# First stages of an attention and feed-forward layer in another order: first slice in two loads, units of the maxima between the keys' stages, values one by one

### What does this kernel compute?

```python
x = x + attn(layernorm(x))
x = x + ffn(layernorm(x))

def attn(x):
    q = x @ q_w.T + q_b
    xd = conv1d(x, conv_w, stride=2, padding=1, per_channel) + conv_b
    k = xd @ k_w.T + k_b
    v = xd @ v_w.T + v_b
    att = softmax(q @ k.T / sqrt(16))        # 16 heads, 4096 x 2048 each
    return (att @ v) @ out_w.T + out_b

def ffn(x):
    h = bitlinear(x, w_fc) + gate * (x @ v.T @ fast_b.T @ u.T)
    r = maximum(h, 0)
    return bitlinear(r * r, w_proj)          # ternary weights with a scale per row
```

### What was edited?

- Slice 0 comes in two loads of 512 tokens, with the identity between them; then the queries' weights, slice 1, the convolution's and keys' weights, slice 2, the values' weights, slice 3. Each group has a semaphore of its own.
- Slice 0's statistics are taken by halves, its even tiles are normalised by VectorE instead of GpSimd. In slices 1 and 2 ScalarE takes six of eight tiles and GpSimd two (four and four before).
- TensorE's list has slice 0's values before the turns of slice 2, one bank of slice 1's values between the keys of slices 2 and 3, the rest of them one bank at a time with two units between. Units that stood between halves of turns or keys move behind the placing of keys.
- The lists of VectorE, ScalarE and GpSimd are put in the order that goes with it.

```diff
             keys_of(0, 0)
             keys_of(0, 1)
             place_keys(0)
+            for pair in range(2):
+                values_of(0, pair)
             for h in range(2):
                 turn_half(2, h)
-                early = max_scores(early, early + 4)
+            early = max_scores(early, early + 4)
             for c in range(KC):
                 keys_of(1, c)
                 early = max_scores(early, early + 4)
             place_keys(1)
+            early = max_scores(early, early + 4)
             for h in range(2):
                 turn_half(3, h)
                 early = max_scores(early, early + 4)
-            for c in range(KC):
-                keys_of(2, c)
+            keys_of(2, 0)
+            early = max_scores(early, early + 4)
+            keys_of(2, 1)
+            place_keys(2)
+            for _ in range(2):
                 early = max_scores(early, early + 4)
-            place_keys(2)
+            values_of(1, 0)
             for c in range(KC):
                 keys_of(3, c)
                 early = max_scores(early, early + 4)
             place_keys(3)
-            for s in range(3):
-                for pair in range(2):
-                    values_of(s, pair)
-                    early = max_scores(early, early + 4)
             early = max_scores(early, early + 4)
+            for s, pair in ((1, 1), (2, 0), (2, 1), (3, 0)):
+                values_of(s, pair)
+                early = max_scores(early, early + 4)
             place_max(0)
-            for pair in range(2):
-                values_of(3, pair)
-                early = max_scores(early, early + 4)
+            values_of(3, 1)
             early = max_scores(early, 2 * before_loop)
...
+        ACT_TILES = ((1, 3, 5, 7), (0, 1, 3, 4, 5, 7), (0, 1, 3, 4, 5, 7), (1, 3, 5, 7))
+        DVE_TILES = ((0, 2, 4, 6), (), (), ())
+        POOL_TILES = ((), (2, 6), (2, 6), (0, 2, 4, 6))
...
-            stats_of_slice(0)
-            e.wait_ge(s_const, 9 * 16)
+            for h in range(2):
+                stats_of_half(h)
+            for h in range(2):
+                normalise_half(h)
+            e.wait_ge(s_qw, 2 * 16)
...
             stats_of_slice(1)
-            stats_of_slice(2)
             lower_queries(0)
             convolve(0)
-            stats_of_slice(3)
+            stats_of_slice(2)
             lower_keys(0)
             convolve(1)
-            reduce_max(0, 6)
+            stats_of_slice(3)
+            reduce_max(0, 2)
             lower_keys(1)
-            reduce_max(6, 14)
+            reduce_max(2, 14)
             lower_keys(2)
-            reduce_max(14, 18)
+            reduce_max(14, 20)
             lower_keys(3)
-            reduce_max(18, BLOCK_UNITS)
+            reduce_max(20, BLOCK_UNITS)
...
             round_queries(0)
             normalise_slice(1)
             turn_slice(1)
-            normalise_slice(2)
             round_keys(0)
             copy_keys(0)
             place_keys(0)
+            normalise_slice(2)
+            values_of_slice(0, (0, 1))
             turn_slice(2)
-            scale_taps(2)
-            normalise_slice(3)
             round_keys(1)
+            scale_taps(2, 0)
             copy_keys(1)
             place_keys(1)
+            normalise_slice(3)
+            scale_taps(2, 1)
             turn_slice(3)
...
-            load_slice(0)
-            for dst, src in ((ident[:, :], ident_f), (cw[:, :, :], contraction(conv_w)), (cb[:, :], conv_b),
-                             (kw, contraction(k_wT)), (kb[:, :], k_b),
-                             (vw, contraction(v_wT)), (vb_all[:, :], row_of_all(v_b).broadcast_to([P, C])),
-                             (qw[:, :, :], contraction(q_wT)), (qb[:, :], q_b)):
+            for h in range(2):
+                e.dma_start(xs[0][:, h * QT:(h + 1) * QT, :], rows(x, h)).then_inc((s_x[0], s_x_second)[h], 16)
+                if h == 0:
+                    e.dma_start(ident[:, :], ident_f).then_inc(s_ident, 16)
+            for dst, src in ((qw[:, :, :], contraction(q_wT)), (qb[:, :], q_b)):
+                e.dma_start(dst, src).then_inc(s_qw, 16)
+            load_slice(1)
+            for dst, src in ((cw[:, :, :], contraction(conv_w)), (cb[:, :], conv_b),
+                             (kw, contraction(k_wT)), (kb[:, :], k_b)):
                 e.dma_start(dst, src).then_inc(s_const, 16)
-            for s in range(1, NSC):
-                load_slice(s)
+            load_slice(2)
+            for dst, src in ((vw, contraction(v_wT)), (vb_all[:, :], row_of_all(v_b).broadcast_to([P, C]))):
+                e.dma_start(dst, src).then_inc(s_vw, 16)
+            load_slice(3)
```

More of the change, by code:

```diff
@@ L187, in build_layer @@
         q_parts = nc.dram_tensor("q_parts", [NB // 2, HALVES, P, CH], F32).ap()
+        s_ident = sem("s_ident")
+        s_qw = sem("s_qw")
         s_const = sem("s_const")
+        s_vw = sem("s_vw")
+        s_x_second = sem("s_x_second")
         s_late = sem("s_late")
@@ L215, in build_layer @@
         s_xn_act = sem("s_xn_act")
+        s_xn_dve = sem("s_xn_dve")
         s_xn_pool = sem("s_xn_pool")
@@ L256, in build_layer @@
         value_uses = [[("v", s, pair) for pair in range(SK // P // 2)] for s in range(NSC)]
-        prologue = [*turns[0], ("q", 0), *turns[1], *key_uses[0], *sel_uses[0], *turns[2], *key_uses[1],
-                    *sel_uses[1], *turns[3], *key_uses[2], *sel_uses[2], *key_uses[3], *sel_uses[3],
-                    *value_uses[0], *value_uses[1], *value_uses[2], ("place", 0), *value_uses[3], ("low",)]
+        prologue = [*turns[0], ("q", 0), *turns[1], *key_uses[0], *sel_uses[0], *value_uses[0], *turns[2], *key_uses[1],
+                    *sel_uses[1], *turns[3], *key_uses[2], *sel_uses[2], value_uses[1][0], *key_uses[3], *sel_uses[3],
+                    value_uses[1][1], *value_uses[2], value_uses[3][0], ("place", 0), value_uses[3][1], ("low",)]
+        ACT_TILES = ((1, 3, 5, 7), (0, 1, 3, 4, 5, 7), (0, 1, 3, 4, 5, 7), (1, 3, 5, 7))
+        DVE_TILES = ((0, 2, 4, 6), (), (), ())
+        POOL_TILES = ((), (2, 6), (2, 6), (0, 2, 4, 6))
         for key in prologue:
@@ L351, in stored, with normalised @@
             return s_qout[pair % 2], HALVES * 16 * (pair // 2 + 1)
+        def normalised(tiles, s, h):
+            return sum(len(tiles[i]) for i in range(s)) + sum(t < (h + 1) * QT for t in tiles[s])
         def norm_group(c, h):
-            return NSC + 2 * c + h
+            return NSC + 1 + 2 * c + h
         def guarded_by_gpsimd(group):
@@ L380, in turn_half @@
             def turn_half(s, h):
-                e.wait_ge(s_const, 9 * 16)
-                e.wait_ge(s_xn_act, (s * ST + (h + 1) * QT) // 2)
-                e.wait_ge(s_xn_pool, (s * ST + (h + 1) * QT) // 2)
+                e.wait_ge(s_ident, 16)
+                e.wait_ge(s_xn_act, normalised(ACT_TILES, s, h))
+                if s == 0:
+                    e.wait_ge(s_xn_dve, normalised(DVE_TILES, s, h))
+                else:
+                    e.wait_ge(s_xn_pool, normalised(POOL_TILES, s, h))
                 for k in range(KC):
@@ L413, in values_of @@
                 i, bank = lend(("v", s, pair))
+                if s == 0 and pair == 0:
+                    e.wait_ge(s_vw, 2 * 16)
                 for j in range(2):
@@ L733, in stats_of_slice, with stats_of_half, normalise_half @@
                 e.wait_ge(s_x[s], 16)
-                layer_norm_stats(s, [xs[s][:, t, :] for t in range(ST)], s * ST)
+                layer_norm_stats(s + 1, [xs[s][:, t, :] for t in range(ST)], s * ST)
+            def stats_of_half(h):
+                e.wait_ge((s_x[0], s_x_second)[h], 16)
+                layer_norm_stats(h, [xs[0][:, t, :] for t in range(h * QT, (h + 1) * QT)], h * QT)
+            def normalise_half(h):
+                at = slice(h * QT, (h + 1) * QT)
+                e.wait_ge(s_rstd, h + 1)
+                e.scalar_tensor_tensor(out=shift[:, at], in0=meanvar[:, at, 0], scalar=-1.0, in1=rstd[:, at],
+                                       op0=ALU.mult, op1=ALU.mult).then_inc(s_shift, 1)
+                for t in DVE_TILES[0][2 * h:2 * h + 2]:
+                    tokens = xs[0][:, t, :]
+                    e.tensor_scalar(tokens, tokens, meanvar[:, t, 0:1], rstd[:, t:t + 1], ALU.subtract, ALU.mult) \
+                        .then_inc(s_xn_dve, 1)
             def convolve(s):
@@ L741, in convolve @@
                         e.wait_ge(s_emptied[i], n + 1)
-                e.wait_ge(s_const, 9 * 16)
+                e.wait_ge(s_const, 4 * 16)
                 e.wait_ge(s_init, 4)
@@ L857, in project @@
                 if c == 0 and h == 0:
-                    e.wait_ge(s_xn_act, NSC * ST // 2)
-                    e.wait_ge(s_xn_pool, NSC * ST // 2)
+                    e.wait_ge(s_xn_act, normalised(ACT_TILES, NSC - 1, 1))
+                    e.wait_ge(s_xn_pool, normalised(POOL_TILES, NSC - 1, 1))
                 else:
@@ L923, in vector @@
```

(84 more changed lines are left out.)

### Where does the old version spend its time?

The page is one execution under the profiler, slowest core; times in us unless marked ns, Lnnn a source line. Parts: engine busy times, 40 slices in busy tenths (PEclk is TensorE's granted clock), DMA queues, the critical chain, the costliest instruction groups (busy, mean ns, idle before and its releaser), DMA issues.

```text
span 1650.2 us, 36682 instructions
## 1 busy us (share of the span) xinstructions
PE 1601.6 (97%) x13686; PEld 693.0 (42%) x13686; DVE 1358.1 (82%) x1400; ACT 1250.3 (76%) x2327; POOL 420.7 (25%) x484
## 2 busy tenths in 40 slices
PE   5989999999999999999999999999999999999998
PEld 2534433344434444344434444344434444344327
DVE  7778888887899779997899879997899879987905
ACT  5646777877787777877787877877787877887893
POOL 8435133025002330025001430025001430024101
PEclk9989999999999999999999999999999999999999
DMA  6721121200101010100101010100101010100000
GB/s 172 136 51 40 65 59 53 46 2 11 24 2 33 2 27 9 34 2 2 33 2 34 2 27 8 34 2 2 34 2 34 2 21 15 34 2 1 2 15 26
DMA packets 34127, 45.34 MB, mean 27 GB/s; under 512 B 5109, under 2 KB 20869, under 8 KB 33941
## 3 DMA queue, kind: packets, MB, share of 16 engines
q1 hardware_dynamic: 33952, 43.00, 11.7%
HBM read 27.68 MB, written 14.68 MB: 26 GB/s over the span
## 4 chain that ended last, share of the span: by engine, by line
PE 91%; ACT 3%; DVE 3%; issue 2%; DMA 1%; POOL 1%; SPq 0%; ACTq 0%; DVEq 0%
PE bank L490 33%; PE bank L470 27%; PE wide L451 11%; PE bank L583 6%; PE bank L591 3%; PE bank L429 2%; ACT ring L1072 2%; PE bank L555 2%; DVE maxes L779 2%; PE bank L500 1%; PE bank L541 1%; PE bank L417 1%; PE wide L591 1%; PE bank L398 1%; PE bank L461 0%
## 5 line engine op out<-in xcount | busy, mean ns | idle before, releaser
L779 DVE TENSOR_REDUCE maxes<-wide 128x2 f32<-128x1024 f32 x1024 | 1234.4, 1223 | 146.7 <-PE wide L451 146.0
L1072 ACT ACTIVATE ring<-bank 128x512 f32<-128x512 f32 x2010 | 1088.5, 596 | 251.7 <-PE bank L470 153.5
L470 PE MATMUL bank<-queries,keys 50*128 50x512 f32 x2010 | 739.9, 447 | 11.6 <-ACT ring L1072 8.3
L451 PE MATMUL wide<-keys,queries 48*128 48x512 f32 x2048 | 735.1, 448 | 5.5 <-DVE maxes L779 5.5
L490 PE MATMUL bank<-ring,values 128*17 128x256 f32 x7936 | 636.1, 392 | 4.3 <-ACT ring L1072 4.3
L470 PEld LDWEIGHTS bank<-queries,keys 50*128 50x128 f32 x2010 | 305.4, 185 | 450.1 <-ACT ring L1072 322.4
L451 PEld LDWEIGHTS wide<-keys,queries 48*128 48x128 f32 x2048 | 297.9, 185 | 18.8 <-issue 18.7
L490 PEld LDWEIGHTS bank<-ring,values 128*17 128x17 f32 x7936 | 131.5, 95 | 344.8 <-issue 207.4
L1275 POOL TENSOR_SCALAR mparts<-maxs 128x16 fp32r<-128x16 f32 x32 | 6.9, 215 | 423.1 <-DVE maxs L787 423.1
L1353 POOL TENSOR_TENSOR relu<-relu 128x512 f32<-128x512 f32 x56 | 58.3, 1042 | 190.2 <-ACT relu L1133 190.2
L1357 POOL TENSOR_TENSOR hidden<-relu,hidden 128x512 fp32r<-128x512 f32 x56 | 71.9, 1284 | 4.7
(11 more groups left out here) (147 smaller groups left out, 867.4 us busy)
## 6 DMA issues: line engine op xcount, KB each, us to landing
queries<-q_parts SPq DMA_DIRECT2D x96, 128.0 KB, 4.1
q_parts<-xT_lo SPq DMA_DIRECT2D x30, 256.0 KB, 2.0
x<-x SPq DMA_DIRECT2D x7, 512.0 KB, 5.9
out<-x SPq DMA_DIRECT2D x14, 256.0 KB, 2.2
keys<-k_parts SPq DMA_DIRECT2D x24, 128.0 KB, 4.8
ring<-x SPq DMA_DIRECT2D x2, 1024.0 KB, 6.8
x_slice<-x SPq DMA_DIRECT2D x2, 1024.0 KB, 11.6
queries<-mrows SPq DMA_DIRECT2D x128, 4.0 KB
```

The lines of the kernel that those rows point to most:

```text
L451: ins = e.matmul(bank[:, half * BANK:(half + 1) * BANK], queries[rows, b % SLOTS, gp, q * P:(q + 1) * P], keys[rows, b % NG * GP + gp, at ...
L470: e.matmul(bank, keys[rows, b % NG * GP + g // 2, kt * P:(kt + 1) * P], queries[rows, b % SLOTS, g // 2, :]).then_inc(s_score, 1)
L779: e.tensor_reduce(maxes[:, b % 2, q, 2 * gp:2 * gp + 2, at], wide[n % 2][:, :].rearrange("p (j n) -> p j n", j=2), AX_X, ALU.max) \
L1072: e.activation(probs[n % RING], banks[USE["s", n][0]], ACT.Exp).then_inc(s_exp, 1)
```

### How fast was the old version?

| | before |
|---|---|
| median of 3 runs | 1649.31 us (1644.99 to 1650.58) |
| the profiled execution | 1651.95 us, its span 1650.2 us |
| PE busy | 1601.6 us, 97% of the span |
| DVE busy | 1358.1 us, 82% |
| ACT busy | 1250.3 us, 76% |
| POOL busy | 420.7 us, 25% |
| PE in the first of 40 slices (41 us each) | 5 tenths; 8 or 9 tenths in all the others |
| PE share of the chain that ended last | 91% |
| granted TensorE clock, mean | 0.995 |

### What did the forecast say?

TensorE was taken to bound the loop and the stretch before it. 0.3 (start) + 4.8 (moved work) + 1 (spread units) - 0.6 (end) is 5.5 us, so 1649.3 becomes 1643.8 us, range 1638.5 to 1649.5.

### Did it help?

About level: a run takes 0.29% more time than it did.

| | before | after |
|---|---|---|
| median | 1648.89 us (1644.99 to 1650.58, 10 runs) | 1653.41 us (1648.66 to 1656.39, 10 runs) |
| ratio, 95% interval | 1 | 1.0029 (1.0016 to 1.0043) |
| profiled execution, its span | 1651.95, 1650.2 us | 1652.20, 1650.4 us |
| mean granted clock of that execution | 0.995 | 0.991 |
| PE busy; PE in the first of 40 slices | 1601.6 us; 5 tenths | 1603.4 us; 6 tenths |

The change made the kernel slower by 0.29%, some 4.8 us. The two profiled executions don't show that: the one of before is slower than each of the 10 runs beside it, the one of after is on the fast side of its ten. What the traces do show is where single microseconds go; how much it is in the mean has to come from the repeated runs.

The account below looks back on a forecast made before the run.

Parts of the forecast that it names:

- The start: Before the first unit: slice 0 turned some 5 us sooner, keys near 22.5 us, first unit near 36.6; 0.3 us won.
- From 36.92 to 95.83 TensorE is the limit: First unit of the maxima to the loop's first score: TensorE bounds this stretch, idle only some 5 us in all.
- so the moved work should shorten this stretch nearly in full: Same stretch: TensorE work put ahead of the first unit comes off its length, 4.8 us.
- the forecast's 4.8: Ahead of the first unit: 4.8 us of TensorE's work, two banks of values and the second half of a turn.
- Six units in a row at the end: End of the first stages: six units in a row, paced by VectorE, lose 0.6 us.
- the spread units: Stretch from first unit to loop: spreading units may save another microsecond of idle time, 1 us in the sum.
- Whatever is saved there should last to the end: Ahead of the loop: time saved before its first score stays saved, as the loop keeps TensorE full, 97% of the span.
- The rival that the prediction named: Slice 2: ScalarE's added work makes its keys 6 to 7 us late, time near 1651 us; no chance of its own.

Follow-up runs that it names:

- the seven extra products: The changed kernel plus seven unread 128x512 products in TensorE's rest ahead of block 0's last maximum: 1653.21 us, ratio 1.0047 to the kernel before.

### Why was the prediction wrong?

The forecast was 1643.8 us, 5.5 us faster, and at most 1649.5; it is 1653.41, slower by 0.29% (0.16 to 0.43). Point by point:

**The start: right.** It said that slice 0 would be turned 5 us sooner, the keys would start near 22.5 us and the first unit near 36.6, with two banks of values behind it. The keys start at 22.84 (27.69 before), the first unit at 35.07 (36.92 before), 1.5 us sooner than forecast. That bit is luck: the forecast took the keys at 5.41 us, as in the profile of before, which was at half clock from 27.8 to 31.2 us, over these very products; after the change they took 3.45. One reading was off: 95.83 us is where the chain of waits takes up the loop's scores; the first of them started at 93.91. The sum doesn't hang on it. With only the new start and the old order of all later stages the kernel took 1644.32 us, 0.20% less than before (0.11 to 0.28%).

**The step that failed: "From 36.92 to 95.83 TensorE is the limit", and "so the moved work should shorten this stretch nearly in full".** It added up TensorE's idle time before the change, some 5 us (4.6 by the trace), and took it to stay as it was. But the stage also has 38 reductions of 1.22 us on VectorE, 46 us of some 57, each of which needs two products from TensorE ahead of it (with them it is one "unit") and frees one of only two wide banks. TensorE is busy only as long as the units are woven between its other work, and the new order bunches them. The traces, by the starts of VectorE's reductions (us; "filled" is the changed kernel with three products that nobody reads in TensorE's rest ahead of the last maximum. Its clock is full from 23.1 to 94.7 us, so it shows the new order nearly without the clock; "new start, old order" keeps the change's loads and shares of the normalising alone, and its clock is at half from 20.8 to 27.6 and then full to 92.5):

| | before | after | filled | new start, old order |
|---|---|---|---|---|
| 1st reduction | 37.4 | 35.5 | 35.8 | 33.6 |
| 13th | 55.9 | 53.8 | 54.1 | 52.1 |
| 31st | 84.6 | 85.0 | 83.5 | 80.9 |
| 33rd | 87.1 | 93.0 | 89.4 | 83.4 |
| first exponential | 94.4 | 100.3 | 96.2 | 90.7 |

With the same start, the new order brings the first exponential 5.5 us later (96.2 - 90.7) than the old one, though the clock favours it. 2.2 us of that are there at the first reduction, which waits behind the two banks of values and the second half of a turn put ahead of it. By the forecast the rest of the stage should have won them back and more. TensorE's time in it, from the first reduction to the first exponential, by the same two traces (the unread products, 2.8 us, counted as idle):

| | old order: length, busy, idle | new order: length, busy, idle |
|---|---|---|
| 1st to 13th reduction | 18.6, 16.0, 2.5 | 18.2, 14.8, 3.4 |
| 13th to 31st | 28.7, 28.6, 0.1 | 29.5, 26.6, 2.8 |
| 31st to first exponential | 9.9, 7.9, 2.0 | 12.7, 6.4, 6.2 |
| sum | 57.1, 52.5, 4.6 | 60.4, 47.9, 12.5 |

So the moved work did leave the stretch: TensorE has 4.6 us less to do in it, as the forecast's 4.8 had it. But its idle time grew by 7.9 us, and the stretch became 3.2 us longer instead of shorter. In the middle part the 2.8 us are 0.96 us of waiting for VectorE's addition to the keys, with no unit between the last keys of slice 2 and their placing, and 1.2 and 0.6 us for a wide bank, as four units follow each other behind the placing. In the last part TensorE would stand idle 3.2 us for the last maximum (in the old order 0.4, and 1.6 for wide banks ahead of it), since with 32 units ahead of it instead of 34 nothing is left to multiply meanwhile, and then 3.1 us for VectorE among the last six units.

**Six units in a row at the end, "paced by VectorE, give about as much back" as the spread units save (0.6 us against 1 us in the sum): mis-sized.** From the 31st reduction to the first exponential it takes 12.7 instead of 9.9 us, with a bank of values less to make (the last 1.5 us at half clock). Put into the kernel before by itself, the new end made that 0.11% slower (0.02 to 0.20%). The spread units saved nothing of their own: the order that was to spread them opened TensorE's 2.8 us of waiting at slice 2's keys. With 34 units ahead of the maximum and two units ahead of the placing of slice 2's keys, all else as changed, the kernel took 1647.96 us, 0.9993 of before (0.9984 to 1.0002): the whole measured loss comes back with two small moves of units, though not the 0.20% that the start wins alone. The second move is the one that is shown: with the first alone it was 1650.81 us at a mean clock of 0.9928, with both 1647.96 us at 0.9932, and between the 13th and the 31st reduction TensorE was then idle 0.1 us instead of 2.8.

**"Whatever is saved there should last to the end": the clock was missing.** No term of the sum had TensorE's granted clock, the mean share of full speed (2.4 GHz) that it was given. The profile of after has 27 us at 1.2 GHz before the last 5 us, that of before 17 us. Over the runs the mean clock is 0.9908 after (10 runs) and 0.9951 before (53 runs), and within the ten runs of after those at 0.994 took 1648.7 and 1649.0 us, those at 0.989 and 0.990 1654.0 to 1656.4: about 1.35 us for each 0.001 on a straight line through the ten, 0.85 through those of before. The 0.0043 that are missing are so worth an estimated 3.7 to 5.8 us, all of the measured 4.8. On these lines, at a clock of 0.994 the changed kernel takes 1649.0 and the one before 1648.9 us; the kernel with the new start and the old order would take 1645.0 on its own line, so at equal clock the new order still costs an estimated 4 us, about what the start wins. The kernel with 34 units ahead of the last maximum would take 1648.7: its fall of 2.6 us in the median is, by these lines, the clock's. The lines are rough, as the clocks are known to 0.001 and one kernel has only 9 to 12 runs.

**The cause of the outcome.** The new order of the later stages loses 9.1 us in the medians against the old order with the same new start (1653.41 against 1644.32 us), 8.1 us by the ratios to the kernel before (1.0029 against 0.9980). At the loop's first exponential this is 5.5 us for the order, in which TensorE waits for VectorE 2.8 us at slice 2's keys and over 6 us around the last maximum and the last six units, and 4.1 us for the clock (100.3 - 96.2, between two runs of one order). The first part eats the start's gain; the second makes the sum a loss. The lower clock goes with the new order and not with the new start (0.9947 with the start alone, 0.9928 with 34 units ahead of the last maximum, 0.9932 with two units moved ahead of the placing besides). By which of the order's rests it is lowered stays open: useless products in the largest one (three of them) raised it to 0.9924 only, with much scatter.

**The rival that the prediction named was not it.** ScalarE's longer list was to make slice 2's keys 6 to 7 us late and the time near 1651 us; its time came nearest, but not by its cause. The keys start at 51.36 us, 2.1 sooner than before (1.7 later than with the new start and the old order), and wait 0.34 us there for GpSimd. ScalarE does stand in the chain there, from 43.4 to 48.6 us, and TensorE rests 1.35 us at 46.3 and 1.12 us at 49.7 around the turns of slice 3, the second for a copy of ScalarE; that is part of why it is busy only 6.89 us of 40 to 50, where it was busy 9.05.

### What carries over to other kernels?

Where one engine seems full because another's short pieces are woven into its list, the stage has two limits: count the second engine's pieces (here 38 of 1.22 us) and ask at each long piece of the first, and at each wait of it, what the second then has to do. Judge an order by the first engine's waits for the second: a rest of the second alone costs nothing. Work moved out of a stretch is won only if the idle time there stays as it was; here 4.6 us left and 7.9 us of idle time came in. Pieces spread over the places where the first engine would wait (here two units ahead of the placing of slice 2's keys) were worth 2.9 us in the medians. When runs of one kernel scatter, set each run's time beside its granted clock before reading a difference of a few microseconds into the order, and test the start and the order of a change each alone: here the start won 3.3 us by the ratio and the order, with its clock, lost 8.1.

### What did the runs show of the hardware?

- The same instructions got different clocks from run to run. The changed kernel and the one with three unread products issue the same up to 83 us; one was at 1.2 GHz from 63.6 to 67.0 us and the other wasn't, and the ten runs of the changed kernel range from 0.989 to 0.994. The Trainium skill says in "TensorE: Matmul & The Clock Gate", "What's actually happening", that the ramp to full rate varies from run to run of one kernel. The traces agree: in five kernels with the same start the first stretch at half clock began at 19.2 to 20.7 us and lasted 3.4 us in three and 6.8 us in two.
- The clock also fell with TensorE nearly full. In the profile of before it fell to half at 109.7 us, when TensorE had rested for longer than 0.1 us only once in the 12 us ahead, for 0.90 us. The Trainium skill says in "TensorE: Matmul & The Clock Gate", "HAM oscillation — how this bites in real kernels", that rests of TensorE bring the half rate back. The long stretch of after does follow a rest (3.18 us, then half clock from 87.5 us), but that fall of before follows none of such a length.
- A product of 128x512 in f32 was made by two instructions, 0.43 us apart at full clock: the seven extra products are 14 instructions and 6.28 us.
